# Two experts' stages: the cast of the hidden activations to f16, on ScalarE instead of VectorE

**Profiler page.** The page is one execution under the profiler, slowest core; times in us unless marked ns, Lnnn a source line. Parts: engine busy times, 40 slices in busy tenths (PEclk is TensorE's granted clock), DMA queues, the critical chain, the costliest instruction groups (busy, mean ns, idle before and its releaser), DMA issues.

```text
span 771.0 us, 19759 instructions
## 1 busy us (share of the span) xinstructions
PE 516.4 (67%) x5739; PEld 424.9 (55%) x5740; DVE 638.9 (83%) x1560; ACT 450.3 (58%) x1049; POOL 419.2 (54%) x490
## 2 busy tenths in 40 slices
PE   1234579999998889899102344667776898899500
PEld 0133357777777779788102231445555887798500
DVE  7999797887877889889399978788887898898566
ACT  3455258888885445445266665689986454444243
POOL 3666048888402565556436642888880555565523
PEclk9975699999999999999655555799999999999955
DMA  9319901111101222222343110111111222222195
GB/s 241 109 56 360 284 19 43 44 45 45 55 1 34 76 80 70 67 75 67 94 125 111 54 56 1 38 46 41 45 41 39 72 75 70 75 79 66 31 272 163
DMA packets 77750, 64.84 MB, mean 84 GB/s; under 512 B 7962, under 2 KB 69728, under 8 KB 77696
## 3 DMA queue, kind: packets, MB, share of 16 engines
q1 hardware_dynamic: 68608, 47.27, 21.7%
q0 software_dynamic: 9088, 16.88, 6.8%
HBM read 32.77 MB, written 33.18 MB: 86 GB/s over the span
## 4 chain that ended last, share of the span: by engine, by line
PE 43%; DVE 37%; issue 8%; ACT 7%; DMA 3%; POOL 1%; DVEq 1%; SPq 0%; ACTq 0%; POOLq 0%
PE bank L1170 13%; PE bank L1169 12%; PE bank L1171 11%; PE bank L1256 3%; DVE x_sb L781 3%; DVE stats L795 3%; DVE ss L1023 2%; PE bank L1356 2%; DVE w L263 2%; DVE h L1110 2%; DVE h L1112 2%; DVE nw_a L833 1%; DVE work L777 1%; ACT tv L543 1%; DVE mv L825 1%
## 5 line engine op out<-in xcount | busy, mean ns | idle before, releaser
L511 POOL DMA_INDIRECT experts_y<-prob,ids x156 | 155.2, 995 | 165.4 <-DVE prob L1117 138.8
L702 ACT ACTIVATE pt<-bank,b 128x256 f32<-128x256 f32 x312 | 122.6, 474 | 140.2 <-PE bank L1171 131.1
L500 POOL DMA_INDIRECT sorted_rows<-w_in,pos_io x128 | 125.2, 978 | 34.4 <-issue 33.9
L1169 PE MATMUL bank<-w,h 128*128 x624 | 122.8, 219 | 4.5 <-DVE h L1112 4.4
L1170 PE MATMUL bank<-w,h 128*128 x624 | 119.9, 220 | 0.2
L1171 PE MATMUL bank<-w,h 128*128 x624 | 119.8, 220 | 0.0
L1112 DVE TENSOR_TENSOR h<-pt,h 128x512 f16<-128x512 f32 x156 | 111.5, 715 | 5.4
L1169 PE MATMUL bank<-xgt,w 128*128 128x256 f16 x312 | 85.5, 274 | 1.7 <-DVE xgt L1099 1.7
L1171 PE MATMUL bank<-xgt,w 128*128 128x256 f16 x312 | 85.5, 274 | 0.0
L1170 PE MATMUL bank<-xgt,w 128*128 128x256 f16 x312 | 85.4, 274 | 0.0
L1110 DVE CAST h<-pt 128x512 f16<-128x512 f32 x156 | 74.1, 475 | 11.0 <-ACT pt L702 9.6
(11 more groups left out here) (219 smaller groups left out, 1667.4 us busy)
## 6 DMA issues: line engine op xcount, KB each, us to landing
sorted_rows<-h SPq DMA_DIRECT2D x2, 5031.0 KB, 25.4
xg<-sorted_rows SPq DMA_DIRECT2D x78, 129.0 KB, 2.2
h<-experts_y SPq DMA_DIRECT2D x10, 512.0 KB, 5.5
x_sb<-in_L_attn_x SPq DMA_DIRECT2D x8, 512.0 KB, 5.4
w_in<-in_L_ffn_w SPq DMA_DIRECT2D x16, 256.0 KB, 3.2
w_in<-in_L_ffn_W SPq DMA_DIRECT2D x16, 256.0 KB, 3.1
out<-x_sb SPq DMA_DIRECT2D x8, 512.0 KB, 4.0
experts_y<-prob,ids POOLq DMA_INDIRECT x156
```

The source lines that it names most:

```text
L500: g.indirect_dma_start(rows_d[l][:, :], bass.IndirectOffsetOnAxis(pos_io[:, p, k:k + 1], 0), row_io[:, p, k, :].bitcast(F16), None).then_i ...
L511: g.indirect_dma_start(y_d[l][:, :], bass.IndirectOffsetOnAxis(ids[:, s % 4, t:t + 1], 0), y_sb[:, s % 2, t, :], None, bounds_check=NT * P ...
L702: a.activation(h32[:, g, c * TS:c * TS + TS], bank[:, 2 + 2 * (r % 2) + g, c * TS:c * TS + TS], ACT.Gelu if l == 0 else ACT.Relu, bias=b1[ ...
L1169: pe.matmul(out, left(0), right(0), start=start, stop=False)
```

**Old kernel.**

| | before |
|---|---|
| median of 3 runs | 775.26 us (772.81 to 777.17) |
| profiled execution, its own time | 772.8 us |
| its span | 771.0 us |
| VectorE busy over the span | 638.9 us (83%) |
| TensorE matmuls busy | 516.4 us (67%) |
| ScalarE busy | 450.3 us (58%) |
| activations (L702) x312 | 122.6 us busy, mean of one 474 ns |
| casts (L1110) x156 | 74.1 us busy, mean of one 475 ns |
| differences (L1112) x156 | 111.5 us busy, mean of one 715 ns |

**Computes.**

```python
# layer 0, for the expert i that the token's router picked
h = jax.nn.gelu(flat_x @ w1[i] + b1[i], approximate=False)   # 128 -> 512
y = h @ w2[i] + b2[i]                                        # 512 -> 128
# layer 1, for the expert of the highest probability
h = jax.nn.relu(jnp.einsum('bsd,edf->besf', x, W1) + b1[:, None, :])
y = jnp.einsum('besf,efd->besd', h, W2) + b2[:, None, :]
```

**Patch.** ScalarE casts both halves of `h32` to f16 behind the four activations of a step, and VectorE keeps the difference alone. The two semaphores `h_hi` and `h_lo` are counted as before; ScalarE now waits, ahead of its casts, until the down product that last read this copy of `h16` is done.

```diff
@@ ScalarE, experts, step
                                          ACT.Gelu if l == 0 else ACT.Relu,
                                          bias=b1[:, l, e, n:n + 1].rearrange("p o c -> p (o c)")).then_inc(S["h"], 1)
+
+                    past(act, S["down"], u - 1)
+                    for g in range(2):
+                        act.wait_ge(S["h"], 4 * u + 2 * g + 2)
+                        a.activation(h16[:, r % 2, 0, 2 * g:2 * g + 2, :].rearrange("p c n -> p (c n)"), h32[:, g, :],
+                                     ACT.Copy).then_inc(S["h_hi"], 1)
@@ VectorE, experts, step
                             hi, lo = (h16[:, ru, n, 2 * g:2 * g + 2, :].rearrange("p c n -> p (c n)") for n in range(2))
-                            dve.wait_ge(S["h"], 4 * u + 2 * g + 2)
-                            v.tensor_copy(hi, h32[:, g, :]).then_inc(S["h_hi"], 1)
                             dve.wait_ge(S["h_hi"], 2 * u + g + 1)
                             v.tensor_tensor(lo, h32[:, g, :], hi, ALU.subtract).then_inc(S["h_lo"], 1)
```

**After the run.** The edit cost 0.92% of the run time.

The changed kernel takes 782.29 us (median of 5 runs, 780.58 to 784.69) against 775.26 us. The ratio is 1.0092, with a 95% interval of 1.0062 to 1.0122: slower by 7 us, where 13 us less had been forecast. The span of the profiled execution goes from 771.0 to 779.1 us.

The account below looks back on a forecast made before the run. VectorE was taken to bound the steps before; after, TensorE's 2.94 us, hindered by rings of nearly the same length to 3.03. That is 0.17 us under 3.20; 78 steps give 13 us off 775.26: 762 us, between 750 and 780.

Parts of the forecast that it names:

- Two steps are in flight and cover most of it: Expert stages: the way from a step's activations to its last subtraction grows some 0.4 us, mostly hidden by two steps in flight.
- VectorE is what keeps the steps above 2.94 us: Expert stages before the change: VectorE works about 3.05 us a step, against 2.94 us for an unheld TensorE step.
- The base of 3.20 us a step: Expert stages before the change: TensorE's time for a step, of 3.43 us, once issue losses at four loop ends are removed.
- the floor of 2.94: Expert stages: a TensorE step that nothing held took 2.94 us.
- Two casts at up to 621 ns on ScalarE: Each expert step: the moved f32 to f16 casts raise ScalarE's work from 1.57 to 2.8 us.
- The ring through the one copy of the f32 tile (2.9 us): Expert steps: four activations (1.57 us), first cast (0.62), its subtraction (0.72), then next step's first activation; just under TensorE's time.
- ScalarE has room: Expert stages: ScalarE idles more than half the time; with both casts its 2.8 us a step stays under TensorE's 2.94.
- The way to the other side: Casts behind both activations delay the difference, ring 3.35 us; TensorE waits, 0.15 us times 78 steps, 787 us; slower: chance 0.20.

**Why the prediction was wrong.**

The main cause of the measured outcome: each step of the expert stages is held by a latency ring over two steps, in which the way from a tile's first activation to its last f16 difference counts in full. Behind the way the ring goes on through the down product of that tile, the transposes and the up product of the tile after next, and back to the first activation, in 2.96 us. Moving both casts to ScalarE, behind its four activations, made that way 3.41 us instead of 3.31, and the plain steps 3.22 us instead of 3.13, though VectorE now idled 1.26 us of a mean turn (from one copy of the transposed tile to the next). With the down product moved one step later, so that the ring has another step in it, the kernel with the casts on ScalarE took 776.3 us and the one with them on VectorE 776.1: the loss of 7 us was gone. In the three kernels with one or both casts on ScalarE and the down product in its old place, the way ran from 2.96 to 3.61 us, and the step stood within 0.04 us of (way + 2.96) / 2.

The prediction said 762 us, 750 to 780, with 0.62 for faster. Point by point:

- "Two steps are in flight and cover most of it", of the longer way to the last difference: this step failed, and it decides the outcome. The two steps' own work on TensorE covers only 2 x 2.87 us, and the ring had used that up: 3.31 + 2.96 = 6.27 us before. Whatever is added to the way costs half of itself in each step. The term was also mis-sized, 0.4 us for a measured 0.1, which kept the loss small.
- "VectorE is what keeps the steps above 2.94 us": only half right. VectorE was full in the kernel before: in 43 of its 64 turns in the stages it idled at most 0.13 us, and these lasted 3.12 us on average. But the ring stood at 3.14 us beside it, and the prediction had no such ring. So VectorE's relief (its busy time between 240 and 360 us fell from 106.85 to 70.13 us) could buy nothing, and the steps grew with the ring.
- The base of 3.20 us a step and the floor of 2.94: each 0.07 us too long. The plain steps were 3.13 us, and with no casts at all 2.87. The two errors cancel in the gain that was hoped for.
- Two casts at up to 621 ns on ScalarE: right in size. They took 643 ns each and 1.16 us for two. The Trainium skill, "ScalarE: Activation LUTs", section "What ACT_TABLE_LOAD costs", has for an activation with immediate scale and bias 186 + 0.833 N ns, and an overlap of about 93 ns between neighbours. An estimate by that page is 612 ns for N = 512 and 1.13 us for two; the trace agrees to about 5%.
- The ring through the one copy of the f32 tile (2.9 us): it exists, but did not bind. ScalarE idled 31.2 us of 120 ahead of its activations, 26.2 of them for TensorE and 4.9 for the difference.
- ScalarE has room: right. With its load put into the kernel before, but nobody waiting for it, the time was 777.0 us, a ratio of 1.0015 (0.9997 to 1.0033).
- The way to the other side, "TensorE waits at each down product", at 787 us: the right consequence, a chance too low, and in part the wrong reason. It blamed the place behind both activations. With each cast right behind its own half's activations the kernel took 790.0 us, slower still. Only the last difference counts.
- What the profile before did show: the last difference ended at 310.89 us, 1.40 us into a step whose last up matmul starts at 1.42 us. The down product started at 1.54 us, as early as it can, but its first matmuls came slowly: the last of the 24 started at 3.07 us instead of 2.82. Nothing of that was marked as a wait.

A gain was there. With the cast of the second half alone on ScalarE, the two engines work side by side, which shortens the way to 2.96 us and takes a cast from VectorE as well; the kernel took 768.7 us.

**What to carry to other kernels.**

When a product, its evictions and the next product form a pipeline of fixed depth, add up the ring once: the way through the other engines, the second product, and the producer's way back to the same point, divided by the steps in flight. Compare it with each engine's busy time per step before moving work. An engine that is full can have a ring of the same length beside it (here 3.12 and 3.14 us), and then relief of the engine alone buys nothing. Split the work so that the last piece's way gets shorter, one half on each engine, rather than so that loads get even.

**What the runs showed of the hardware.**

- A late operand costs TensorE more than the wait. A down product whose inputs were there early ran its 24 matmuls, each with its weight load, 0.056 us apart, in 1.35 us with its end (no casts at all; down product a step later). Where the last difference ended less than 0.16 us ahead of its start, every second or third of the first matmuls took 0.11 us, and the starts spread over 1.54 us instead of 1.28; the pace recovered as the lead grew to 0.4 us. From the difference to the next step it was 1.73 us throughout (235 steps), although the profile marks hardly any wait. The Trainium skill, "TensorE: Matmul & The Clock Gate", section "Architectural detail: the array is 16× 32×32, not 1× 128×128", says that TensorE can pull weight loads ahead of running matmuls; that a load held back by a semaphore loses this lead would fit, but no run here separates it.
- The lower clock came after loop ends. TensorE stands still at the end of each loop of eight steps (between 240 and 360 us four times, 8.0 us together in the kernel before), and in some cases the next step ran at a granted clock of 0.62 to 0.66 and took 4.3 to 4.7 us for some 3.3. Apart from the first steps of a stage there was one in the kernel before, two after the change, three with ScalarE's load added and three with each cast behind its half, four with one cast moved, and with the down product later five with the casts on VectorE and six with them on ScalarE, where four stops took 9.3 us, the longest 2.6. There was none with no casts, where four took 6.9 us, the longest 1.9. But in the kernel before a stop of 2.0 us was followed by a slow step and stops of 2.1 and 2.2 us were not, so the length alone doesn't decide.
- VectorE's second cast of a step took 0.58 us in the kernel before, its first 0.43, and the differences 0.74 and 0.69. With one cast left on VectorE the mean was 432 ns for the cast and 694 for the difference. What slows the second pair was not tried.
